# MoE down-projections grouped by tile height, and look-back transposes at the full 128x128

### Which function is being tuned?

```python
# MoE, run twice: T = 512 tokens per sequence, E = 8, HALF = 192
logits = xf @ gate_w.T
topk_logits, topk_idx = jax.lax.top_k(logits, 2)
comb = jnp.zeros((N, E)).at[jnp.arange(N)[:, None], topk_idx].add(softmax(topk_logits))
out = 0
for e in range(E):
    y = jax.nn.silu(xf @ wg[e].T) * (xf @ wu[e].T) @ w_down[e].T      # 192 -> 128
    out = out + comb[:, e:e + 1] * y
return silu(xf @ sg_gate.T) * (xf @ sg_up.T) @ sg_down.T + out        # the shared expert

# local attention, run four times: 8 heads of 64, windows of 64 tokens
bk, bv = look_around(bk), look_around(bv)       # own window and the one before
sim = jnp.einsum('bhwid,bhwjd->bhwij', bq, bk)
sim = jnp.where((i < j) | (i > j + WINDOW) | (j == -1), -big, sim)
out = jnp.einsum('bhwij,bhwjd->bhwid', jax.nn.softmax(sim, axis=-1), bv)
```

### What does the change do?

It has two parts. In the MoE, the down-projections of a pass were issued main, tail, main, tail for each block and expert; now all mains of the pass come first and then all tails, the tails alternating between the two experts, and both experts are reported ready at the end of the pass. The main products set `start` only for the first block of a bank and the tails `stop` only for the last. In local attention, the look-back transpose took 64 queries by 64 columns; it now takes all 128 queries by 128 columns, of which the first 64 columns are zero for the rows of the other half and only the first 64 queries' results are read. Its place in PSUM grows from 192 to 256 columns a head, and the copies read the same 192 of them with the new stride.

```diff
--- before.py
+++ after.py
@@ -369,18 +369,21 @@
 
                         pe.wait_ge(self.hid.sem, self.hid.at(g, MOE_PASS_UNITS[q][-1] + 1))
                         tail = len(MOE_PASS_UNITS[q]) - 1
-                        for j in range(tail):
-                            e = 2 * q - 1 + j if q else 0
+                        experts = [(j, 2 * q - 1 + j if q else 0) for j in range(tail)]
+                        block_of = lambda e, b: down_bank[e % 2][:, b * DIM:(b + 1) * DIM]
+                        for j, e in experts:
 
                             pe.wait_ge(self.accd.sem, self.accd.at(g, NB * (e - 1) if e >= 2 else (0, -NB)[e]))
-                            r = TAIL * j
                             for b in range(NB):
-                                o = down_bank[e % 2][:, b * DIM:(b + 1) * DIM]
-                                pe.matmul(o, h[:, q % 2, j, b * P:(b + 1) * P], W["wdm"][:, e, :],
-                                          start=True, stop=False)
-                                ins = pe.matmul(o, h[r:r + TAIL, q % 2, tail, b * P:(b + 1) * P],
-                                                W["wdt"][r:r + TAIL, q, :], start=False, stop=True)
-                            ins.then_inc(self.down.sem, 1)
+                                pe.matmul(block_of(e, b), h[:, q % 2, j, b * P:(b + 1) * P], W["wdm"][:, e, :],
+                                          start=(b == 0), stop=False)
+                        for b in range(NB):
+                            for j, e in experts:
+                                r = TAIL * j
+                                ins = pe.matmul(block_of(e, b), h[r:r + TAIL, q % 2, tail, b * P:(b + 1) * P],
+                                                W["wdt"][r:r + TAIL, q, :], start=False, stop=(b == NB - 1))
+                                if b == NB - 1:
+                                    ins.then_inc(self.down.sem, 1)
 
                     up(0)
                     for q in range(MOE_PASSES):
@@ -901,7 +904,7 @@
                     v.wait_ge(self.pT_ps.sem, self.pT_ps.at(g, k + 1))
                     v.wait_ge(self.pv.sem, self.pv.at(g, k // 2 - 1))
                     c = BAND if k >= PAIRS else P
-                    src = p_bank[:, 0:2 * BAND].rearrange("p (j c) -> p j c", j=2)[:, :, 0:c]
+                    src = p_bank[:, :].rearrange("p (j c) -> p j c", j=2)[:, :, 0:c]
                     v.tensor_copy(pT[:, k % 4, :, 0:c], src).then_inc(self.pT_ready[0].sem, 1)
 
                 def add(g, t):
@@ -1115,11 +1118,10 @@
                     copied = self.pT_ready[(k - 1) % 2]
                     pe.wait_ge(copied.sem, copied.at(g, (k + 1) // 2 if k % 2 else k // 2))
                     for j in range(2):
-                        o = p_bank[:, j * BAND:(j + 1) * BAND]
+                        o = p_bank[:, j * 2 * P:(j + 1) * 2 * P]
                         ins = pe.transpose(o[:, 0:P], probs[:, k % 8, j, P:2 * P], W["ident"])
                         if k >= PAIRS:
-                            ins = pe.transpose(o[:, P:BAND], probs[0:WINDOW, k % 8, j, 0:P],
-                                               W["ident"][0:WINDOW, 0:WINDOW])
+                            ins = pe.transpose(o[:, P:2 * P], probs[:, k % 8, j, 0:P], W["ident"])
                     ins.then_inc(self.pT_ps.sem, 1)
 
                 def times_v(g, par, k):
```

### What did one profiled run look like?

One profiled execution on the slowest core, in us unless ns is written; L12 is line 12 of the kernel. 1 busy time (PEld: TensorE's weight loads), 2 busy tenths in 40 slices (PEclk: granted clock), 3 DMA queues, 4 the chain that ended last, 5 costly groups with the idle time before them and its releaser, 6 DMA issues. The chain is left out here.

```text
span 9138.8 us, 158437 instructions
## 1 busy us (share of the span) xinstructions
PE 8080.1 (88%) x43712; PEld 4614.8 (50%) x43712; DVE 5600.6 (61%) x13785; ACT 4153.8 (45%) x9832; POOL 3155.7 (35%) x3564
## 2 busy tenths in 40 slices
PE   8999677777699989999899986888888999899997
PEld 4555344444355546665566653222224666556664
DVE  3444577777444447776577755666665777567764
ACT  1121255555311116665366641555555566356662
POOL 0000244444300006665266632111113666256660
PEclk9999787777899999999999987888898999999998
DMA  1000121121000000000000001211120000000001
GB/s 32 0 0 0 33 47 41 38 47 47 13 0 0 0 20 1 1 1 4 16 1 0 0 10 32 46 47 47 47 47 21 1 1 1 16 4 1 1 1 37
DMA packets 130692, 160.47 MB, mean 18 GB/s; under 512 B 75743, under 2 KB 120490, under 8 KB 124714
## 3 DMA queue, kind: packets, MB, share of 16 engines
q1 hardware_dynamic: 128042, 151.15, 6.7%
q10 hardware_dynamic: 1920, 1.57, 0.1%
HBM read 96.60 MB, written 37.75 MB: 15 GB/s over the span
## 5 line engine op out<-in xcount | busy, mean ns | idle before, releaser
L996 ACT ACTIVATE loc_probs_s<-loc_s,loc_biases,loc_rn 128x192 f32<-128x192 f32 x2048 | 1029.3, 511 | 588.8 <-DVE loc_biases L893 543.0
L792 POOL TENSOR_TENSOR loc_probs_s<-loc_probs_s,loc_rs 128x384 f32<-128x384 f32 x1024 | 858.4, 838 | 740.9 <-DVE loc_rs L898 740.4
L1548 DVE TENSOR_REDUCE rotary_tops<-rotary_a 128x1 f32<-128x512 f32 x1024 | 654.4, 684 | 386.1 <-PE rotary_a L1838 384.0
L1108 PE MATMUL loc_s<-loc_kT,loc_qT 64*128 64x192 f32 (+1 forms) x4096 | 887.9, 337 | 0.0
L1108 PEld LDWEIGHTS loc_s<-loc_kT,loc_qT 64*128 64x128 f32 x4096 | 611.5, 187 | 384.1 <-issue 384.1
L773 POOL TENSOR_TENSOR loc_rn<-loc_ss,common_minus_half 128x16 f32<-128x16 f32 x256 | 748.3, 2923 | 165.0 <-DVE loc_ss L853 101.9
L905 DVE COPY loc_pT<-loc_p 128x384 f32<-128x384 f32 (+1 forms) x512 | 267.8, 523 | 779.7 <-PE loc_p L1121 635.1
L1702 ACT ACTIVATE rotary_pT<-rotary_b 128x512 f32<-128x512 f32 x1024 | 545.4, 605 | 337.7 <-PE rotary_b L1868 328.2
L259 DVE TENSOR_TENSOR moe_h<-moe_sg,moe_u 128x512 f32<-128x512 f32 x448 | 305.1, 686 | 630.5 <-ACT moe_sg L319 630.5
L319 ACT ACTIVATE moe_sg<-moe_g 128x512 f32<-128x512 f32 x448 | 264.9, 597 | 923.4 <-PE moe_u L365 923.1
L1548 DVE TENSOR_REDUCE causal_tops<-causal_a 128x1 f32<-128x128 f32 (+3 forms) x1024 | 466.7, 485 | 342.8 <-PE causal_a L1841 339.7
(11 more groups left out here) (262 smaller groups left out, 17715.0 us busy)
## 6 DMA issues: line engine op xcount, KB each, us to landing
causal_q_rows<-causal_q_held SPq DMA_DIRECT2D x48, 384.0 KB
causal_k_rows<-causal_k_held SPq DMA_DIRECT2D x48, 384.0 KB
rotary_q_rows<-rotary_q_held SPq DMA_DIRECT2D x48, 384.0 KB
rotary_k_rows<-rotary_k_held SPq DMA_DIRECT2D x48, 384.0 KB
causal_k_held<-causal_parts SPq DMA_DIRECT2D x80, 128.0 KB, 3.2
rotary_k_held<-rotary_parts SPq DMA_DIRECT2D x80, 128.0 KB, 5.2
ffn_shifted<-stage_Y SPq DMA_DIRECT2D x64, 128.0 KB
ffn_shifted<-stage_Y SPq DMA_DIRECT2D x64, 127.0 KB
```

What stands on the lines that cost most here:

```text
L792: pl.tensor_tensor(p_, p_, rs[:, k, :].unsqueeze(2).broadcast_to([P, 2, BAND]), ALU.mult)\
L996: act.activation(probs[:, k % 8, j, H:2 * P], s_bank[k % 2][:, j * BAND:(j + 1) * BAND], ACT.Exp, bias=bias[:, k, j:j + 1], scale=rn[:, k ...
L1108: ins = pe.matmul(bank[:, j * BAND + skip:(j + 1) * BAND], qT[rows, t % 2, h // 2, :], kT[rows, h // 2, t * P - WINDOW + skip:(t + 1) * P] ...
L1548: v.tensor_reduce(tops[:, par, b, h:h + 1], a_bank[a % 3][:, 0:keys], AX.X, ALU.max, negate=True).then_inc(self.top.sem, 1)
```

### How fast was the old version?

| | |
|---|---|
| time, median of 3 runs | 9135.37 us (9135.05 to 9164.59) |
| profiled execution | 9140.56 us, span 9138.8 us |
| TensorE busy (PE) | 8080.1 us, 88% |
| VectorE busy (DVE) | 5600.6 us, 61% |
| ScalarE busy (ACT) | 4153.8 us, 45% |
| GpSimd busy (POOL) | 3155.7 us, 35% |
| mean granted TensorE clock | 0.919 of full speed |
| first MoE, 40 to 600 us | PE 543.47, DVE 246.37, ACT 111.18 us busy of 560; granted clock 0.98 |
| MoE down-projections | L379 x2304, 549.2 us busy; L381 x2304, 559.1 us busy |
| transposes of probabilities | L1119 x2048, 619.9 us busy; L1121 x1536, 419.5 us busy |

### What was expected?

TensorE was taken to set the pace in both the MoE and local attention. Net savings of 360 us in the MoE and 240 in the look-back transposes made 600 us off 9135, so 8535 us, range 8400 to 8700.

### What happened to the run time?

Run time went down by 8.4%.

The kernel went from 9135.21 us (four runs) to 8370.96 us (8360.34 to 8399.85, four runs): a ratio of 0.9162, 95% interval 0.9132 to 0.9192. The profiled execution took 8360.34 us, with a span of 8358.6 us against 9138.8 us.

What follows compares the result with a forecast made beforehand.

Steps and rivals of the forecast that it cites:

- TensorE's own saving in both terms: MoE down-projections: 330 to 450 us saved; local-attention look-back transposes: about 300 us over 768 units.
- the waits that come back: Local attention: some of about 300 us returns as waits, leaving 240; MoE: 25 us taken off for VectorE.
- The mechanism: MoE products and look-back transposes: the change of tile height costs, about 0.17 us each time among MoE products.
- The strongest case against: Both parts: height changes free, weight loads set pitch, wider transposes and late experts cost; about 9300 us, slower 0.02.
- the low end of the cost: MoE down-projections after the change: 510 us, with tails at 170 us if the two row halves overlap.
- The price of the late report: MoE: VectorE gets both experts together and adds eight blocks before the next hidden unit; 25 us taken off.
- The MoE sum: MoE: 330 to 450 us saved on TensorE, 25 taken off for VectorE, net 360 us.
- The local-attention term: Look-back transposes: four take 0.50 to 0.55 us for 0.92, about 300 us over 768 units, counted as 240.

### Why the time fell by more than the forecast

The main cause of the measured gain is that TensorE changes its tile height (between 128-row and 64-row instructions) far less often. In the MoE stages a change between float32 products costs 0.195 us: a product of two instructions took 0.42 us with a change after it, and 0.223 us without. A pass of two experts had 16 such changes and has 2, the shared expert's pass had 8 and has 2: 1984 fewer in all, which at that price is 387 us. In the local-attention stages there are 3072 fewer, and TensorE's time outside its waits fell by 396 us, 0.13 us for each. With the MoE order alone changed the kernel took 8734.24 us for 9147.63, and with the transposes alone 8801.9; both together took 8370.96 us for 9135.21.

The forecast was 600 us off 9135, that is 8535 us: 360 in the MoE and 240 in local attention. The step that failed is the size of TensorE's own saving in both terms, which was put too low; the waits that come back were right in local attention and too small in the MoE.

- **The mechanism was right.** The forecast said that the change of height costs. The rivals were that a tail waits for the main product that it accumulates onto, and that the small transposes are slow in themselves. With the tails moved one block behind, so that none follows the product it adds to but nearly every product still changes the height, a product still took 0.42 us. The two MoE stages became 68 us shorter there, where the 320 changes that this order also avoids make 62 us; the whole took 9063.15 us for 9147.63. With the 64x64 transposes kept and only put next to each other, 1536 changes fewer, the kernel took 8957.17 us for 9147.63. The Trainium skill, page "TensorEngine Tiling (Array Packing)", section "Key Properties", says that "Changing tiling mode (not just tile) drains the TensorE". The traces agree that such a change costs time, which they put at 0.195 us among products and about 0.13 us among transposes; whether the engine drains in it they do not show.

- **The strongest case against did not come.** It held that changes of height are free and that weight loads set the distance between starts, for about 9300 us. Weight loads of the mains lasted 186 to 192 ns both before and after, and their instructions start 0.112 us apart once the height stays.

- **In the MoE, TensorE's saving was mis-sized.** It was put at 330 to 450 us, from a cost of the down-projections after the change of 510 to 630. Summed from start to start, mains and tails took 473.1 us of the first stage before and 248.6 after, of which 20.8 is waiting: 245 us saved in a stage, 490 in two, and a cost after of 456. Of the 490, 387 are changes of height; the other 103 are the overlap of the two halves of the rows, which the low end of the cost counted on. That end still stood 54 us too high, since its distances between starts, 0.124 us for one tile size and 0.074 where halves alternate, were read from stretches that had a change of height or width in them; without one they are 0.112 us, and half of that when two halves alternate. With the tails run expert by expert instead of alternating, the kernel took 8438.0 us, 67 more, so the overlap is real; whether it hangs on the halves or on the PSUM banks, which alternate with them, is open. The Trainium skill, page "TensorEngine Tiling (Array Packing)", section "Key Properties", says that different tiles can load and multiply in parallel, which the 1.09 us for sixteen alternating tails and 1.08 us for eight of one half bear out.

- **The price of the late report was too small, and hid part of this.** The forecast took off 25 us because VectorE gets both experts of a pass together at its end. TensorE's waits for VectorE's hidden units and additions rose from 25.7 us over the whole program to 78.5 and 41.6, which is 94 us. Two places carry it. The last two passes follow each other with no up-projection between, so the last one waits 1.3 us for eight additions, 32 times; and the hidden units of the next sequence come late behind additions and gate. In the kernel with the tails expert by expert, reporting the first expert early shortened the MoE stages by 41 us, 27 of them waits.

- **The MoE sum then closes but for a part that was not forecast.** 490 less 94 is 396, and the MoE gave 418 for the 360 forecast. The up-projections and the gate's products, which no edit touched, took 24 us less outside waits. The granted clock stood at its lower level (1.2 GHz) for 109 us of TensorE's work in the two MoE stages before and for 50 us after, and where it did, two up-projection instructions took 1.7 to 1.9 us from start to start instead of 0.86; that this is the 24 us was not tested.

- **The local-attention term is the largest miss, and it too is TensorE's saving.** 300 us of TensorE time less 60 us given back as waits made 240; the four stages gave 342, and with the transposes changed alone 333, in a whole time 346 us less. The waits grew by 55 us, near the 60, so they are not what failed. The saving was 396 us instead of 300: 0.52 us for each of the 768 units with a look-back, and not 0.39. Of it 330 us lie between the first of the transposes and what follows them: four took 0.92 us and take 0.50, where 0.50 to 0.55 was forecast. The other 66 lie in later instructions, which the forecast left at nothing, reading the price only up to the start of the next instruction. A part of a change is charged behind that: the four instructions that followed a unit's transposes took 0.58 us before and take 0.53. Another part may be the clock, which stood at its lower level for 124 us of these stages before and for 64 after.

- **The waits came back in two stages, not in four.** In the first layer of each local transformer, where VectorE also makes the statistics of the layer norm, VectorE rose from 74% to 80% of the stage, TensorE's waits grew by 23 and 26 us, and the stages gained 72 and 73 us. In the second layer VectorE stands at 76%, the waits grew by 1 and 4 us, and the gain was 101 and 96.

- **Not forecast and not explained.** The rotary stage was 35.1 us shorter and the causal one 13.6 us longer, with granted clocks of 0.88 for 0.85 and 0.76 for 0.78. With the MoE part alone the rotary stage took as long as before, and with only the tails moved one block behind it took 23 us less, so it follows neither part. One and the same kernel varies like this too: the changed kernel took 8360.34 us in the profiled execution, at a mean granted clock of 0.920, and 8399.85 us in another, at 0.914. The two parts alone, 418 and 342 us, would make 8375 us, still below the range.

### What carries over to other kernels?

Count the changes of tile height (and of width) in TensorE's order, and price one from the trace as the distance between starts across a change less the distance between starts without one, with the first instruction behind the change included, since a part of the price falls there; do it before looking at the size of the products. Group instructions of one height, pad a small one to full height where it stands alone between tall ones, and within the short group alternate the halves of the rows (and, as here, the PSUM banks). Then see which engine had been fed in the gaps: reporting results only at the end of a group is paid for where two groups follow each other with nothing between.

### What did the runs show of the hardware?

- A change between 128-row and 64-row instructions costs the same whether the instruction after it depends on the one before (0.42 us a product in both orders).
- The price is paid on both sides of the first instruction of the new height: from the last main instruction to the first tail 0.21 us (332.74 to 332.95), from that to the second tail of the same half 0.21 us (332.95 to 333.16), and 0.11 us from there on.
- A change of width costs too: from the last of four 128-column instructions to the first 64-column one the starts lay 0.20 us apart (4006.60 to 4006.80), against 0.11 us among the four.
- At one height, float32 instructions with 128 moving columns start 0.112 us apart whether they use 128 rows or 64, so an instruction of fewer rows saves nothing by itself.
- Tails of one half followed by tails of the other half (and into another PSUM bank) overlap in part without being interleaved in the program: 1.64 us for sixteen, where two separate groups would need about 1.99.
- A stage that no edit touched, the rotary one, took from 1276 to 1311 us between these kernels, as the granted clock of its span went from 0.88 to 0.85. A difference of 30 us in the whole time is therefore better judged by the spans of the stages, and those vary as well: the two MoE stages together by 5.5 and 11.5 us in the kernels that left them alone.
